# A two-layer attention and expert kernel: one order of attention groups for all engines, local layer in blocks of 32 queries

## The chip, the core and the metric

The kernel runs on one core of a Trainium2 chip. The metric is the device time in microseconds of one execution, as the median of several runs.

## What is computed

The input is 4 sequences of 512 tokens with 128 features. Two attention layers with 16 query heads of 8 features and 4 key heads follow each other: a global one (causal) and a local one, in which a query sees the 32 keys up to its own. Then come a layer norm, a router that picks 2 of 8 experts for each token, the experts, and a second layer norm. Cut to what matters:

```python
x = x + global_latent_attn(rmsnorm(x, norm1_w), ...)     # causal, 4 x 512 tokens
x = x + local_gqa_attn(rmsnorm(x, norm2_w), ...)         # mask = (diff >= 0) & (diff < 32)
x = layernorm(hidden + x)
# router: top 2 of 8; expert e: silu(x @ gw.T) * (x @ uw.T) @ dw.T, times a mean weight of e
x = layernorm(x + experts(x))
# in each attention: q, k rotated (rope), divided by their rms per head,
# probs = softmax(where(mask, q @ k.T / sqrt(8), -1e30)); out = probs @ v
```

## The kernel before

Each engine has its own program, and semaphores tie them together. The four sequences are taken as two passes (`it`) of two halves (`u`). `b = 2 * it + u` names a sequence.

Each sequence and layer is **prepared** first: `project` (L571) makes queries, keys and values on TensorE, ScalarE copies them to `raw` (L902) and squares them, VectorE rotates them and forms mean squares (L1109 to L1124), ScalarE and VectorE form inverse roots, `scale` (L1133 to L1153) splits queries and keys into two f16 terms each (`qk16`) and scales the values, and `turn_queries` and `turn_keys` (L586, L596) transpose them. `copy_heads` and `copy_queries` bring them to `qT` and `kT1` or `kT2`. A head's four terms of 8 features fill 32 rows, so four key heads lie on the 128 rows.

The **global layer** has 20 groups of 1024 score columns for a sequence. Two groups, heads 0 and 1 and then heads 2 and 3, form a quad, and there are 10 quads. `score` (L615) multiplies 128 keys (32 rows by 128 columns of the array) with up to 512 queries. `parts1(k)` names the parts: five quads have 1, 2, 1, 2 and 2 of them, with 512 query columns in sum for each head. Each part begins with a 128 by 128 triangle. ScalarE takes the exponential of a whole group (L952) into one of six buffers `probs`. GpSimd zeroes what lies above the diagonal (`affine_select`, L504), and `value1` (L635) multiplies with the values two quads later, in four column tiles of 32 that write the four heads' rows of `ps_o`. `ps_s` holds two groups.

The **local layer** has 8 groups for a sequence: 64 queries against 128 keys (64 of them before the block), all 16 heads in 4 matmuls. The mask is added by a matmul of the identity with a bias table (L619), and the score goes on top (L621). Keys are kept spread over four zero-filled planes `kT2[:, j]`. `value2` (L651) comes three groups later.

Between the layers stand `turn_outputs` (L695), `normalise` (L1175 to L1193), `turn_normalised` (L703), `copy_outputs`, `project_outputs` (L711), `residual1` (L1199), `turn_x2` (L557), and, at the end of a sequence, `finish` (the same steps for the local layer, then `residual2` with the layer norm) and `route` (`turn_x1` L719, `router_logits` L727, `choose`, `ranks` L737, `place`, then 8 scatters by GpSimd, L514).

The order of attention stages is G0, G1, L0, L1, G2, G3, L2, L3 (G global, L local, the number is the sequence). Each stage is a loop over groups, and the side work is hung beside it by tables of steps such as `BESIDE_01 = (1, 3, 6, 6, 8, 14, 20, 22)`. TensorE and ScalarE follow these tables; VectorE has a list of calls of its own order, and GpSimd a third (all selects of two sequences, then scatters). `x_in`, `xT`, `qT` and others have two buffers, one for each half, and both layers share them.

Then follow a table of tiles, 39 expert tiles (L838, L847 on TensorE), and the final sum and layer norm.

Of the kernel before, what the change touches and what calls it, by code (L numbers as in the profile page):

```python
# [39 lines left out]
P = 128  # L40
D = 128
# [19 lines left out]
PAD = 64  # L61
BLK = 64
MB = S // BLK
# [8 lines left out]
GROUPS = (20, MB)  # L72
QUADS = GROUPS[0] // 2
UNITS = (QUADS, MB)
# [13 lines left out]
def window_bias():  # L88

    key = np.arange(P)[:, None] - BLK  # L90
    diff = np.arange(BLK)[None, :] - key
    block = np.where((diff >= 0) & (diff < WIN), 0.0, MASKED).astype(np.float16)
    return np.ascontiguousarray(np.broadcast_to(block[:, None, :], (P, REP, BLK)).reshape(P, REP * BLK))
# [85 lines left out]
def block_program(nc: bass.Bass, x_tok, x_feat, w_qkv1, w_kv_down_t, w_kv_up, w_qkv2, wo, norm_w,  # L179
# [4 lines left out]
    with ExitStack() as ctx:  # L184
# [10 lines left out]


# [4 lines left out]
        window_sb = sb("window_sb", [P, REP * BLK], F16)  # L201
# [17 lines left out]
        x_in = [sb(f"x_in{u}", [P, QT, D]) for u in range(HALVES)]  # L219
        xT = [[sb(f"xT{l}_{u}", [P, S]) for u in range(HALVES)] for l in range(2)]  # L220
# [13 lines left out]
        rot = sb("rot", [P, QT, NH, HD])  # L234
        qk16 = [sb(f"qk16_{u}", [P, QT, NH, TERMS, HD], F16) for u in range(HALVES)]
        qT = [sb(f"qT{u}", [P, REP, S], F16) for u in range(HALVES)]
        kT1 = [sb(f"kT1_{u}", [P, S], F16) for u in range(HALVES)]
        kT2 = [sb(f"kT2_{u}", [P, KVH, PAD + S], F16) for u in range(HALVES)]
        v1 = [sb(f"v1_{u}", [P, QT, KVH, 2, HW]) for u in range(HALVES)]
        v2 = [sb(f"v2_{u}", [P, MB, KVH, HW]) for u in range(HALVES)]  # L240
        PN = 6
        probs = [sb(f"probs{n}", [P, 1024]) for n in range(PN)]
        o_sb = [[sb(f"o_sb{l}_{n}", [P, S]) for n in range((2, QT)[l])] for l in range(2)]
        rden = sb("rden", [P, QT * H])
        on = sb("on", [P, QT, D])
        oT = sb("oT", [P, S])
# [23 lines left out]
        x_loaded = [Event(sem(f"x_loaded{u}"), 32) for u in range(HALVES)]  # L270
        qkv_ready = events("qkv_ready", 2, 2)
        raw_ready = events("raw_ready", 2, 2)
        sq_ready = events("sq_ready", 2, 2)
        arg_ready = events("arg_ready", 1, 1, start=1)
        ln_ready = events("ln_ready", 1, 1)
        guess_ready = events("guess_ready", 1, 1)
        inv_ready = events("inv_ready", 1, 1)
        v_ready = events("v_ready", 1, 1, start=1)
        split_ready = events("split_ready", 1, 1, start=1)
        turned = events("turned", 3, 3)  # L280
        qT_a = events("qT_a", 1, 1)
        qT_b = events("qT_b", 1, 1)
        kT_ready = events("kT_ready", 1, 1)
        scores = Event(sem("scores"), 2 * sum(GROUPS))
        exped = Event(sem("exped"), 2 * sum(GROUPS), start=1)
        masked = [Event(sem(f"masked{u}"), GROUPS[0]) for u in range(HALVES)]
        pv = Event(sem("pv"), 2 * sum(UNITS), start=1)

        o_out = [[Event(sem(f"o_out{l}_{u}"), (2, QT)[l], start=l) for u in range(HALVES)] for l in range(2)]

        o_turned = [[Event(sem(f"o_turned{l}_{u}"), (2, QT)[l], start=l) for u in range(HALVES)] for l in range(2)]
        on_part = events("on_part", 2, 4)
# [27 lines left out]


        first = {(0, 0): 0, (0, 1): GROUPS[0], (1, 0): 2 * GROUPS[0], (1, 1): 2 * GROUPS[0] + GROUPS[1]}
        first_unit = {(0, 0): 0, (0, 1): UNITS[0], (1, 0): 2 * UNITS[0], (1, 1): 2 * UNITS[0] + UNITS[1]}
        LAG = 3
        LAG_QUADS = 2
# [54 lines left out]
        def diagonals(g, k):  # L380

            step, width = ((512, P), (512, 2 * P), (256, P))[(0, 1, 0, 1, 2)[k % 5]]
            tri = probs[g % PN][:, :].rearrange("p (h n) -> p h n", n=step)[:, :, 0:width]
            return tri, [[0, 1024 // step], [0, width // P], [1, P]]
# [1127 lines left out]
```

## Time and profile before

| | |
|---|---|
| median of 3 runs | 438.19 us (432.74, 438.19, 438.34) |
| profiled execution | 434.97 us |
| its span, first to last instruction | 433.2 us |
| TensorE, VectorE, ScalarE, GpSimd busy | 307.0, 223.4, 197.3, 133.0 us |
| TensorE's mean granted clock | 0.899 |
| exponentials of the attention (L952) | 112 |

The span and the rows below are those of the profiled execution. Its own time is 1.8 us above its span. PE is TensorE, PEld its weight loads, DVE VectorE, ACT ScalarE and POOL GpSimd. A timeline row has start, duration, engine, line, operation, output and inputs, the tile of the array in rows and columns, the shape, the count, and in brackets the idle time before it with what ended it. Ends of matmuls are modelled; f32 matmuls appear as two instructions each.

### The profile page before, as it was taken

What the parts mean: (1) busy time and instruction counts of PE and PEld (TensorE: products, weight loads), DVE (VectorE), ACT (ScalarE), POOL (GpSimd) and SP (SyncE); (2) the same over time, 40 slices, a digit from 0 to 9 for tenths busy, and PEclk for the clock granted to TensorE, in tenths of its full rate; (3) what the DMA queues carried; (4) which work ended last, traced back from release to release, by engine and by line L of the source; (5) the groups of instructions that cost most, each with busy time, mean ns of one, the idle gap of its engine ahead of it and who ended that gap; (6) DMA issues with size and microseconds to landing.
All of it is one profiled execution on the core that took longest, in us unless ns stands there. A gap on an engine that the chain in (4) does not pass through costs nothing. (4 is left out here: it accounts for less than half of the span.)

```text
span 433.2 us, 8796 instructions
## 1 busy us (share of the span) xinstructions
PE 307.0 (71%) x2759; PEld 219.9 (51%) x2760; DVE 223.4 (52%) x673; ACT 197.3 (46%) x303; POOL 133.0 (31%) x178
## 2 busy tenths in 40 slices
PE   3179887786876886796887843039999999999400
PEld 2132442554544244433645432029999999999300
DVE  3845338565754646768473565703444444343265
ACT  3089798464655962695754611012332233222103
POOL 9025336000001621247730060701323333333220
PEclk9999999999996887799989995559999999999755
DMA  7999910010000000000100010266877777773053
GB/s 191 254 320 263 201 50 0 2 50 0 2 2 1 2 0 2 1 2 21 58 25 2 2 37 12 55 221 189 232 234 236 221 217 233 215 225 120 27 193 97
DMA packets 39598, 45.63 MB, mean 105 GB/s; under 512 B 3473, under 2 KB 32705, under 8 KB 39441
## 3 DMA queue, kind: packets, MB, share of 16 engines
q1 hardware_dynamic: 36640, 37.88, 32.0%
q0 software_dynamic: 2640, 7.25, 4.7%
q8 instruction: 17, 0.28, 0.3%
q10 hardware_dynamic: 288, 0.11, 0.1%
q14 instruction: 13, 0.10, 0.1%
HBM read 30.21 MB, written 15.03 MB: 104 GB/s over the span
## 5 line engine op out<-in xcount | busy, mean ns | idle before, releaser
L952 ACT ACTIVATE probs<-ps_s 128x1024 f32<-128x1024 f32 x112 | 109.5, 1025 | 38.1 <-PE ps_s L621 20.1
L504 POOL TENSOR_SCALAR_AFFINE_SELECT probs<-probs 128x512 f32<-128x512 f32 (+1 forms) x80 | 50.9, 640 | 131.2 <-ACT probs L952 130.5
L838 PE MATMUL ps_s<-by_sin,staged 128*128 128x128 f32 x624 | 78.3, 280 | 0.0
L838 PEld LDWEIGHTS ps_s<-by_sin,staged 128*128 128x128 f32 x624 | 74.9, 197 | 0.1
L532 POOL DMA_INDIRECT expert_rows<-by_sin,idu x39 | 37.3, 957 | 89.9 <-DVE by_sin L1402 73.0
L1038 ACT ACTIVATE probs<-ps_s 128x512 f32<-128x512 f32 x39 | 23.3, 597 | 64.6 <-PE ps_s L838 64.6
L514 POOL DMA_INDIRECT routed_rows<-x,slot x32 | 31.7, 990 | 49.2 <-issue 49.2
L635 PE MATMUL ps_o<-probs,v 128*32 128x256 f32 (+3 forms) x512 | 46.2, 473 | 0.9 <-POOL probs L504 0.9
L847 PE MATMUL ps_w<-mlp_down_sb,probs 128*128 x312 | 42.5, 279 | 2.3 <-DVE by_sin L1402 2.0
L1392 DVE TENSOR_TENSOR probs<-probs,ps_s 128x512 f32<-128x512 f32 x39 | 26.8, 687 | 30.7 <-PE ps_s L838 30.6
L847 PEld LDWEIGHTS ps_w<-mlp_down_sb,probs 128*128 128x128 f32 x312 | 37.8, 191 | 4.7 <-issue 4.3
L615 PE MATMUL ps_s<-qT,kT 32*128 32x384 f16 (+3 forms) x256 | 31.3, 334 | 11.0 <-ACT probs L952 9.3
L619 PE MATMUL ps_s<-window_sb,half_sb 128*128 128x256 f16 x128 | 30.0, 275 | 11.0 <-ACT probs L952 5.9
L615 PEld LDWEIGHTS ps_s<-qT,kT 32*128 32x128 f16 x256 | 8.0, 95 | 45.8 <-ACT probs L952 36.4
L621 PE MATMUL ps_s<-qT,kT 128*128 128x256 f16 x128 | 29.9, 274 | 0.0
L1044 ACT COPY by_sin<-ps_w 128x128 f32<-128x128 f32 x39 | 10.4, 267 | 35.2 <-PE ps_w L854 19.5
L1402 DVE TENSOR_SCALAR by_sin<-ps_w,mean_w 128x128 f32<-128x128 f32 x39 | 13.7, 350 | 23.7 <-issue 17.2
L619 PEld LDWEIGHTS ps_s<-window_sb,half_sb 128*128 128x128 f16 x128 | 12.5, 98 | 20.6 <-issue 11.9
L1396 DVE SCALAR_TENSOR_TENSOR idu<-by_cos,te_order 128x1 uint32<-128x1 f32 x39 | 8.4, 218 | 24.7 <-DMA expert_rows<-by_sin,idu 15.5
L651 PE MATMUL ps_o<-probs,v 128*32 128x256 f32 x256 | 20.3, 405 | 0.0
L695 PE MATMUL ps_w<-eye_sb,o_sb 128*128 128x128 f32 x96 | 14.6, 302 | 7.7 <-DVE on L1193 5.4
L586 PE MATMUL ps_w<-half_sb,qk 128*128 128x128 f16 x128 | 9.7, 236 | 13.8 <-issue 13.8
(190 smaller groups left out, 413.6 us busy)
## 6 DMA issues: line engine op xcount, KB each, us to landing
staged<-in_experts SPq DMA_DIRECT2D x39, 512.0 KB, 3.6
routed_rows<-pad_rows SPq DMA_DIRECT2D x8, 1122.0 KB, 14.6
by_cos<-routed_rows SPq DMA_DIRECT2D x39, 66.0 KB, 2.0
mlp_down_sb<-in_down_t POOLq DMA_DIRECT2D x1, 2048.0 KB, 13.1
v<-expert_rows SPq DMA_DIRECT2D x4, 512.0 KB, 5.7
x_in<-in_x_tok SPq DMA_DIRECT2D x4, 256.0 KB, 2.8
xT<-in_x_feat SPq DMA_DIRECT2D x4, 256.0 KB, 3.7
expert_rows<-by_sin,idu POOLq DMA_INDIRECT x39
```

What stands on the lines that cost most here:

```text
L504: nc.gpsimd.affine_select(out=tri, in_=tri, compare_op=ALU.is_ge, fill=0.0, base=0, pattern=pattern, channel_multiplier=-1).then_inc(maske ...
L514: nc.gpsimd.indirect_dma_start(rows, bass.IndirectOffsetOnAxis(ap=slot[u][:, k, t:t + 1], axis=0), x1[it * HALVES + u][:, t, :], None).the ...
L532: nc.gpsimd.indirect_dma_start(parts, bass.IndirectOffsetOnAxis(ap=idu[n][:, 0:1], axis=0), ys[n % 2], None).then_inc(placed[n % 2], 16)
L615: last = nc.tensor.matmul(ps_s[:, g % 2, 512 * h + off:512 * h + off + width], kT1[u][rows_j, P * kt:P * kt + P], qT[u][rows_j, c, P * kt: ...
L619: nc.tensor.matmul(ps_s[:, g % 2, 256 * j:256 * j + 256], eye16, window_sb[:, 0:REP * BLK], start=True, stop=False)
L621: last = nc.tensor.matmul(ps_s[:, g % 2, 256 * j:256 * j + 256], kT2[u][:, j, BLK * n:BLK * n + P], qT[u][:, :, BLK * n:BLK * n + BLK], st ...
L635: last = nc.tensor.matmul(ps_o[32 * j:32 * j + HW, bank, P * kt:S], v1[u][:, kt, j, c % 2, :], probs[(g + j // 2) % PN][:, col:col + width ...
L838: last = nc.tensor.matmul(ps_s[:, turn % 2, col:col + P], staged[turn][:, col:col + P], xsT[turn % 2], start=True, stop=True)
L847: last = nc.tensor.matmul(ps_w[:, 1, 0:D], hid[n][:, P * f:P * f + P], mlp_down_sb[:, bass.ds(e * (FC * D) + f * D, D)], start=(f == 0), s ...
L952: nc.scalar.activation(probs[g % PN][:, :], ps_s[:, g % 2, :], ACT.Exp, scale=SCALE).then_inc(exped.sem, 1)
L1038: nc.scalar.activation(sg[n], ps_s[:, n, 0:F], ACT.Silu).then_inc(silu_ready, 1)
L1392: nc.vector.tensor_tensor(hid[n], sg[n], ps_s[:, n, F:2 * F], ALU.mult).then_inc(hid_ready, 1)
```

## The change

1. **One order.** `TIMELINE` lists 60 slots for all engines: G0 (10 quads), G1 (10), L0 (2), G2 (10), L1 (2), G3 (10), L2 (2), 5 empty, L3 (2), 7 empty. The local layer of a sequence now stands behind the next sequence's global one. Side work is called at half slots `n`, by tables per sequence (`FIRST`, `SECOND`, `FINISH`, `ROUTE`) that TensorE, ScalarE and VectorE all follow. A value product comes two slots after its quad's scores in both layers.
2. **Local layer in blocks of 32 queries against 64 keys.** Four groups for a sequence instead of eight (16 exponentials fewer in all). One matmul adds the mask to 64 key rows and 512 columns, and four score matmuls of 128 columns follow, for each of two heads and two halves of the rows. Keys no longer lie in four planes. Values are kept in two shifts (`v2[:, 2, ...]`), with sums in two places.
3. **Triangles as a bias on TensorE.** After each part of a global score, four matmuls of 32 rows by 32 columns add -30000 above the diagonal. GpSimd's selects and the semaphore `masked` are gone, so a value product waits for the exponential.
4. **Buffers.** `x_in` and `xT[0]` have one buffer per sequence, all loaded at the start on SP's queue ahead of the padding of the routed rows; `qT`, `kT`, `rot`, `on` and `oT` have one per layer. GpSimd waits for all four sequences' tokens before it loads the down weights. The memsets of keys and values differ, and two of the copies in `scale` become one.

```diff
+QUADS = (10, 2)
+LAG = 2
+TIMELINE = ([(0, 0, k) for k in range(10)] + [(0, 1, k) for k in range(10)] + [(1, 0, k) for k in range(2)]
+            + [(0, 2, k) for k in range(10)] + [(1, 1, k) for k in range(2)]
+            + [(0, 3, k) for k in range(10)] + [(1, 2, k) for k in range(2)] + [None] * 5
+            + [(1, 3, k) for k in range(2)] + [None] * 7)
...
-            for it in range(PASSES - 1):
-
-                for u in range(HALVES):
-                    sp.wait_ge(x_used[u].sem, x_used[u].at(it, 1))
-                    load_tokens(it + 1, u)
-
...
-                    pool.wait_ge(exped.sem, exped.at(it, g + 1))
-                    pool.sem_inc(pool_passed, 1)
-                    tri, pattern = diagonals(g, n // 2)
-                    nc.gpsimd.affine_select(out=tri, in_=tri, compare_op=ALU.is_ge, fill=0.0, base=0,
-                                            pattern=pattern, channel_multiplier=-1).then_inc(masked[u].sem, 1)
...
+            def score(n):
+                l, b, k = ORDER[n // 2]
...
+                pe.wait_ge(exped.sem, exped.at(0, max(n - 1, 0)))
+                for h in range(2):
+                    j = 2 * (n % 2) + h
+                    rows_j = slice(HW * j, HW * j + HW)
                     if l == 0:
+                        for kt, c, off, width in parts1(k):
+                            nc.tensor.matmul(ps_s[:, n % 2, 512 * h + off:512 * h + off + width],
+                                             kT[0][u][rows_j, PAD + P * kt:PAD + P * kt + P], qT[0][u][rows_j, c, P * kt:S], start=True, stop=False, skip_group_check=True)
+                            for part in range(4):
+                                keys = slice(PAD * part, PAD * part + PAD)
+                                last = nc.tensor.matmul(ps_s[keys, n % 2, 512 * h + off:512 * h + off + P], eye16[rows_j, rows_j],
+                                                        window_sb[rows_j, HALF + P * part:HALF + P * part + P],
+                                                        start=False, stop=(part == 3), skip_group_check=True)
                     else:
+                        each_query = eye16[rows_j, rows_j].unsqueeze(1).broadcast_to((HW, 512 // PAD, PAD))
+                        for half_no in range(2):
+                            keys = slice(HALF * half_no, HALF * half_no + HALF)
+                            nc.tensor.matmul(ps_s[keys, n % 2, 512 * h:512 * h + 512], window_sb[rows_j, 0:HALF], each_query,
+                                             start=True, stop=False, skip_group_check=True)
+                            for piece in range(4):
+                                t, par = 2 * k + piece // 2, piece % 2
+                                at = P * t + HALF * half_no + PAD * par
+                                col = 512 * h + P * piece
+                                last = nc.tensor.matmul(ps_s[keys, n % 2, col:col + P], kT[1][u][rows_j, at:at + HALF],
+                                                        qT[1][u][rows_j, :, at:at + PAD], start=False, stop=(piece == 3),
+                                                        skip_group_check=True)
+                last.then_inc(scores, 1)
...
+                    for piece in range(4):
+                        for j in range(KVH):
+                            col = 512 * (j % 2) + P * piece
+                            last = nc.tensor.matmul(ps_o[32 * j:32 * j + HW, bank, P * piece:P * piece + P],
+                                                    v2[u][:, piece % 2, 2 * k + piece // 2, j, :],
+                                                    probs[(2 * q + j // 2) % PN][:, col:col + P], start=True, stop=True, skip_group_check=True)
...
+            for i, quad in enumerate(TIMELINE):
+                if quad is not None:
+                    score(2 * quads_to[quad] - 2)
+                for work in beside:
+                    work(2 * i)
+                if quad is not None:
+                    score(2 * quads_to[quad] - 1)
+                if i >= LAG and TIMELINE[i - LAG] is not None:
+                    value(quads_to[TIMELINE[i - LAG]] - 1)
+                for work in beside:
+                    work(2 * i + 1)
...
+FIRST = {1: (0, 5, 12, 14), 2: (20, 24, 28, 29), 3: (44, 48, 53, 54)}
+SECOND = {0: (15, 24, 26, 28, 29, 31, 34, 38, 39), 1: (35, 48, 50, 53, 54, 56, 59, 62, 63),
+          2: (59, 72, 74, 76, 77, 79, 82, 86, 87), 3: (83, 92, 93, 94, 95, 96, 98, 100, 101)}
+FINISH = {0: (46, 48, 58, 60, 61, 64), 1: (70, 72, 78, 80, 81, 84), 2: (94, 95, 97, 98, 99, 102), 3: (108, 110, 111, 112, 113, 114)}
+ROUTE = {0: (67, 70), 1: (88, 90), 2: (104, 106), 3: (115, 116)}
```

## Rows read from the trace of the kernel before

**Rows 1.** The page, part 1: busy us, share of the span, instructions.

```profile
PE 307.0 (71%) x2759; PEld 219.9 (51%) x2760; DVE 223.4 (52%) x673; ACT 197.3 (46%) x303; POOL 133.0 (31%) x178
```

**Rows 2.** Stretches: length, busy us of PE, PEld, DVE, ACT, POOL, clock, DMA.

```profile
22.70:46.10 23.40, 20.12 (x176) 7.69 (x176) 10.95 (x22) 20.22 (x25) 10.78 (x18) 1.00 1.18 291
46.10:79.90 33.80, 26.63 (x293) 11.49 (x292) 18.72 (x37) 25.81 (x32) 14.18 (x22) 1.00 0.26 61
79.90:103.70 23.80, 18.26 (x182) 12.23 (x181) 14.79 (x35) 14.84 (x21) 0.00 (x0) 1.00 0.08 23
103.70:133.00 29.30, 21.24 (x201) 15.01 (x199) 16.33 (x55) 15.15 (x23) 0.42 (x1) 0.96 0.01 1
133.00:172.50 39.50, 29.79 (x261) 14.27 (x260) 21.76 (x76) 24.97 (x33) 13.01 (x20) 0.80 0.00 1
172.50:205.00 32.50, 25.13 (x252) 11.70 (x253) 24.06 (x65) 22.73 (x29) 16.22 (x23) 0.91 0.03 8
205.00:230.00 25.00, 19.81 (x183) 12.87 (x182) 15.18 (x35) 15.05 (x21) 12.28 (x13) 0.93 0.11 36
230.00:251.30 21.30, 18.43 (x181) 12.42 (x178) 9.95 (x53) 11.12 (x16) 0.12 (x1) 1.00 0.01 2
251.30:288.70 37.40, 6.83 (x42) 5.51 (x40) 18.79 (x95) 3.66 (x7) 15.62 (x16) 0.62 0.27 90
```

**Rows 3.** Last value product (timeline of TensorE), and a step of the chain.

```profile
250.67 0.64 PE L651 MATMUL ps_o<-probs,v 128*32 128x256 f32 x8
...
280.12 4.25 DMA routed_rows<-x,slot
```

**Rows 4.** Timeline of TensorE, at 206 us and at 229.7 us.

```profile
206.06 1.09 PE L695 MATMUL ps_w<-eye_sb,o_sb 128*128 128x128 f32 x8 [0.21 <-DVE o_sb L1175]
...
229.75 0.27 PE L619 MATMUL ps_s<-window_sb,half_sb 128*128 128x256 f16 x1 [1.50 <-DVE kT L1165]
```

**Rows 5.** Timeline of TensorE in the first global stage.

```profile
29.32 0.60 PE L615 MATMUL ps_s<-qT,kT 32*128 32x512 f16 x2 [0.31 <-ACT probs L952]
...
41.23 0.39 PE L615 MATMUL ps_s<-qT,kT 32*128 32x512 f16 x2 [0.20 <-ACT probs L952]
41.55 1.06 PE L635 MATMUL ps_o<-probs,v 128*32 128x512 f32 x8
42.54 0.91 PE L615 MATMUL ps_s<-qT,kT 32*128 32x128 f16 x8
```

**Rows 6.** Timeline of TensorE in a local stage, from 118.7 us.

```profile
118.67 0.27 PE L619 MATMUL ps_s<-window_sb,half_sb 128*128 128x256 f16 x1
118.77 0.27 PE L621 MATMUL ps_s<-qT,kT 128*128 128x256 f16 x1
118.98 0.64 PE L651 MATMUL ps_o<-probs,v 128*32 128x256 f32 x8
119.55 0.56 PE L586 MATMUL ps_w<-half_sb,qk 128*128 128x128 f16 x7
```

**Rows 7.** Timeline of TensorE from 124.3 us.

```profile
124.34 0.83 PE L711 MATMUL ps_w<-wo_sb,oT 128*128 128x128 f32 x6
125.11 1.27 PE L651 MATMUL ps_o<-probs,v 128*32 128x256 f32 x17
```

**Rows 8.** Groups by shape before 290 us: busy us, mean ns, idle before.

```profile
L571 PE MATMUL ps_w<-wqkv,xT 128*128 128x192 f32 x64 | 16.5, 415 | 3.5 <-DMA xT<-in_x_feat 2.1 <-DVE on L1193 1.4
...
L737 PE MATMUL ps_w<-sel,half_sb 128*128 128x40 f16 x20 | 1.2, 187 | 4.4 <-DVE sel L1257 4.4
...
L952 ACT ACTIVATE probs<-ps_s 128x1024 f32<-128x1024 f32 x112 | 109.5, 1025 | 38.1 <-PE ps_s L621 20.1 <-PE ps_s L615 17.6
...
L504 POOL TENSOR_SCALAR_AFFINE_SELECT probs<-probs 128x512 f32<-128x512 f32 x48 | 35.1, 733 | 36.8 <-ACT probs L952 36.4
```

**Rows 9.** Timeline of all engines in the routing tail.

```profile
261.38 1.11 PE L719 MATMUL ps_w<-eye_sb,x 128*128 128x128 f32 x4 [5.08 <-DVE x L1229]
...
268.13 0.19 DVE L1257 TENSOR_TENSOR sel<-sel 128x32 f16<-128x32 f32 x1
```

More of the change, by code:

```diff
@@ L688, in turn_outputs @@
+                last.then_inc(pv.sem, 1)
+                if ends:
+                    o[bank].lend(o_out[l][u], it, (k // 5 if l == 0 else k) + 1)
+                    uses[0] += 1
+            def turn_outputs(it, l, u):
+                for n in range(2):
                     pe.wait_ge(o_out[l][u].sem, o_out[l][u].at(it, (2, n + 1)[l]))
-                    w[n % 2].wait_free(pe)
+                    w[n].wait_free(pe)
                     for k in range(4):
@@ L1220, in residual2, with first_result @@
                 tell(dve, nc.vector.scalar_tensor_tensor(out=var, in0=gap, scalar=0.25, in1=var, op0=ALU.mult, op1=ALU.add), zarg_ready[u], it, 1)
+            def first_result(chain, it, u):
+                mean, gap, var, root = (ln_s[:, n, :] for n in range(4))
                 dve.wait_ge(zguess_ready[u].sem, zguess_ready[u].at(it, 1))
@@ new lines, in finish, with work, route @@
+            def finish(b, steps):
+                it, u = divmod(b, HALVES)
+                def work(n):
+                    if n == steps[2]:
+                        normalise(chain, it, 1, u)
+                    if n == steps[4]:
+                        residual2(chain, it, u)
+                    if n == steps[5]:
+                        first_result(chain, it, u)
+                return work
+            def route(b, steps):
+                it, u = divmod(b, HALVES)
+                def work(n):
+                    if n == steps[0]:
+                        take_logits(chain, it, u)
+                        choose(chain, it, u)
+                    if n == steps[1]:
+                        take_ranks(chain, it, u)
+                        place(chain, it, u)
+                        add_weights(chain, it, u)
+                return work
@@ L1343, in _ @@
+            beside = ([second_layer(b, SECOND[b]) for b in range(B)] + [first_layer(b, FIRST[b]) for b in range(1, B)]
+                      + [finish(b, FINISH[b]) for b in range(B)] + [route(b, ROUTE[b]) for b in range(B)])
+            for n in range(len(ALONE)):
+                first_layer(0, ALONE)(n)
+            for n in range(2 * len(TIMELINE)):
+                for work in beside:
+                    work(n)
             after_loop = chain.base + chain.n
```

605 lines of the change are left out of this document (235 added, 370 removed).

## The prediction

> **What bounds the kernel now.** I read the page first. TensorE is the busiest engine, 71% of the span, ScalarE has 46% [rows 1]. A mean over the span says little, so I cut the span where the kernel changes its task. The reader should see four global stages (23.4, 33.8, 39.5 and 32.5 us, 129 in all), four local ones (23.8, 29.3, 25.0 and 21.3 us, 99 in all), and a routing tail of 37.4 us [rows 2]; experts and the end follow. The attention stages run from 22.7 to 251.3 us: 228.6 us. The diff leaves the routing tail, the experts and the end as they are but for their buffers. The chain that ended last runs, behind the last value product (L651 at 250.67), through the last scatter's landing [rows 3]; these start from the last local value product, so whatever the attention stages gain or lose comes out whole at the end. I therefore forecast one number, the time of that last product, now 251.3 us.
>
> In a well filled global stage ScalarE works through exponentials back to back, 112 in 109.5 us [rows 8], and TensorE waits for them: the score at 41.23 starts after an idle time whose releaser is the exponential of L952 [rows 5]. So now ScalarE sets a quad (two groups) at 2.0 us. The local stages and the seams are set by chains over all engines: from L695 of sequence 3 to its first local score take 206.06 to 229.75, 23.7 us [rows 4].
>
> **What TensorE pays per shape.** This decides the case. A matmul's modelled end lies some 0.16 us behind its last column: L621 lasts 0.27 us but the next starts 0.10 to 0.11 us after it, for 256 columns [rows 6]. So a f16 column costs 0.42 ns and 128 columns 0.055 us. Where the next matmul has another tile shape, it starts 0.21 us after L621's start instead of 0.11 (L621 to L651, 128*128 to 128*32), and 0.07 us ahead of L651's modelled end on the way back (L651 to L586), not 0.16 [rows 6]. The same 0.07 stands between L635 (128*32) and L615 (32*128), both ways [rows 5]. Every change of tile shape that I found costs 0.10 us more than no change, whether rows or columns of the tile change, and L711 to L651, both f32, shows that the type isn't the reason: L711's six instructions last 0.83 us from 124.34, L651 starts at 125.11, 0.06 ahead of their end [rows 7]. The Trainium skill (TensorEngine Tiling (Array Packing), Key Properties) says that changing the tiling mode drains the engine, and with that the trace agrees for the pairs it holds.
>
> **The change part by part.**
>
> 1. Triangles as a bias on TensorE. GpSimd's 80 selects go, the 48 larger ones 0.73 us each [rows 8]; GpSimd has idle time, they delay only a value product that comes two quads later, so I give their removal nothing. In their place each part of a score and each of its two heads gets four matmuls of 32 rows, 32 columns, 128 moving columns. A group of heads has 1.6 parts on average (1, 2, 1, 2, 2 in five quads), so 3.2 pairs of part and head; the 80 groups have 256 pairs. The order within a pair is one 32*128 matmul, then four 32*32. The next head's 32*128 follows. Price of a pair: into the small shape 0.10, the four, if beside each other as L651's four column tiles are (eight instructions of 256 columns take 0.57 us to the next start [rows 6], where even f16 ones in a row would take 0.88), 0.055 and 0.015 of issue, and back 0.10: 0.27 us. The streams of 512 columns for each of two heads no longer overlap, since the biases of the first head stand between them: 0.43 us. A group costs 0.43 + 3.2 x 0.27 = 1.29 us; now it is 0.32 us, L615 at 41.23 to L635 at 41.55 [rows 5]. No row shows a step from 32*128 to 32*32. Bounds: 0 if that step is free, 0.10 for each of 512 steps, 51 us. I take 0.10, as both a change of rows alone and one of columns alone cost it, and I keep both ends. The value product of a quad stays at 1.0 us (41.55 to 42.54) [rows 5]. A global quad is 2 x 1.29 + 1.0 = 3.6 us of TensorE against 2.0 us of ScalarE: TensorE becomes the bound of all forty, 143 us (now 2 x 0.32 + 1.0, 66 us).
>
> 2. Local layer in blocks of 32. Eight groups a sequence become four, 112 exponentials become 96, 16 x 0.98 = 16 us off ScalarE [rows 8]; TensorE is no longer waiting for it, so this buys nothing by itself. A new group has, for each of two heads and two halves, a 512-column bias and four 128-column scores in one shape, 4 x (0.21 + 4 x 0.055), less 0.05 where halves overlap, 1.55 us; the value product of a quad is four pieces of two f32 passes, about 1.06 us. A quad is 2 x 1.55 + 0.1 + 1.06 = 4.3 us, so 8.5 us a sequence; now 8 x (0.87 + 0.1 + 0.57) = 12 us (eight starts 0.11 apart, then L651) [rows 6]. Eight copies of local outputs on ScalarE and twelve of 16 small copies of keys on VectorE go too, beside TensorE.
>
> 3. TensorE's side work. The ten groups L571, L695, L586, L711, L703, L727, L719, L596, L557 and L737 hold 72.5 us; their first and last are in [rows 8]. About 12.7 us of them lie before the first score and behind the last value product, and 32 of L695's 96 instructions go, 4.9 us. 55 us stay, 13 of them in part 5's chain: 42 us.
>
> 4. One common order, values two quads behind, buffers per layer and per sequence. It takes away waits at seams where VectorE serves another order than TensorE. Each moved step brings its ScalarE and VectorE part in the same slot; a slot is now 3.6 us, so the VectorE chains between two steps are covered. Two more token loads (four issues) stand ahead of the padding on SP's queue; the first scatter that needs it is over 100 us later, so nothing. GpSimd's load of the down weights waits for all tokens and is needed behind the attention: nothing. The scatters of early sequences no longer stand behind selects on GpSimd; only the last one's counts at the end. Without these covers it would be those four issues. Waits that stay: for stalls between slots and for a slower TensorE at the start (at 29.32 two L615 of 512 columns take 0.60, at 41.23 they take 0.39 us [rows 5], though the clock shown for the stretch is 1.00 [rows 2]) I allow 10 us, between 0 and the 50 us that TensorE now waits (228.6 less 66 + 49 + 64 of work), nearer to the low end because TensorE is now the scarce engine.
>
> 5. The last sequence. Its global values end with the third local layer's quads; then comes the chain of 23.7 us [rows 4] with nothing but sequence 2's finish in it. Then its four local scores; in their second slot stands sequence 2's routing, on which the first value product now queues: 4.65 of scores, 7.0 from turning x1 to the selection on VectorE (261.38 to 268.32 in the tail) [rows 9], 0.5 for ranks, 2.1 of values, 14 us.
>
> **Sum.** 143 + 25.5 (three local sequences) + 42 + 10 + 24 + 14 = 258.5, say 260 us in place of 228.6: the last value product at 283 us, 31 to 32 us later. The profiled execution took 434.97 us around a span of 433.2; 434.97 + 32 = 467. It lies within the three runs shown (432.74 to 438.34, median 438.19), so I add 1: **468 us**.
>
> **Rivals.**
> *The step to 32*32 is free* (faster). For it: no row shows that pair, and both are four-row-group shapes. Then a pair costs 0.07, a group 0.65, a quad 2.4 us; the sum is 96 + 25.5 + 42 + 10 + 38 = 211, last value 234, time 434.97 - 17 = 418. Against it: L621 to L651 changes only columns and costs 0.10. It decides at 0.04 us a step: below that the change gains. Chance 0.14.
> *Only one of the two steps costs*: 26 us less than forecast, 442. A shape-wide wait seen on both ways in rows 5 and 6 speaks against it. Chance 0.10.
> *The four biases don't run beside each other* (slower still). 256 x 3 x 0.055 = 42 us more, 510. Four column tiles over the same rows do in rows 6. The Trainium skill (TensorE: Matmul & The Clock Gate, on small tiles) says that row and column tiles compose, which is against this rival. Chance 0.04.
> *The common order doesn't remove waits* (the change doesn't do what it says): TensorE keeps 50 us of waiting, 40 above the forecast: 508. In-order engines with one fixed list can do that, but long slots cover the chains. Chance 0.04.
> The forecast case, 0.68, has its own range of 455 to 490.
>
> **How the numbers follow.** Two per cent (429 and 447) is about what this measurement can tell from no change. Slower: 0.68 + 0.04 + 0.04 and a third of the second rival, 0.79. Same: most of the second and a little of the first, 0.10. Faster: the first, 0.11. The range 420 to 492 takes in the lower reach of the forecast case, the second rival and about half of the first; it leaves out the rest of that and the last two.
>
> **What would show it.** In the profile after: TensorE's starts of the new bias, 0.1 us and more behind the start plus stream of the score; some 1.3 us from a global group's first matmul to the next group's; exponentials of global quads spaced 1.8 us with ScalarE idle on TensorE; last local value near 283 us; 37 us and 121 us stages unchanged. I am wrong if global groups take 0.65 us, if a common cause moves the expert stage, or if the last local layer starts right behind the third.

## The result, and where the time went

The changed kernel takes 567.0 us (median of 4 runs, 563.26 to 569.34), the kernel before beside it 438.26 us (4 runs): ratio 1.297, 95% interval 1.284 to 1.310. I had forecast 468 us with a range of 420 to 492. The sign was right; the loss was over four times the one forecast. In what follows, ratios and their intervals leave out runs more than 1.5% above the fastest of their kernel, while medians take in all runs.

First the page of the changed kernel: busy time by engine, the clock in 40 slices, and four of its groups. They answer to [rows 1, 8].

```profile
PE 464.7 (83%) x3815; PEld 291.8 (52%) x3816; DVE 207.0 (37%) x649; ACT 184.0 (33%) x279; POOL 79.8 (14%) x102
...
PEclk9555555585555565556569557556559999999975
...
L892 ACT ACTIVATE probs<-ps_s 128x1024 f32<-128x1024 f32 x96 | 98.2, 1024 | 175.3 <-PE ps_s L592 134.8
L588 PE MATMUL ps_s<-qT,kT 32*128 32x128 f16 (+3 forms) x256 | 105.2, 411 | 0.7 <-ACT qT L874 0.7
L626 PE MATMUL ps_o<-probs,v 128*32 128x256 f32 (+3 forms) x512 | 73.3, 704 | 0.0
L592 PE MATMUL ps_s<-window_sb,half_sb 32*32 32x128 f16 x1024 | 71.8, 271 | 0.0
```

TensorE is now at work 83% of the span, and the exponentials (L892) wait 134.8 us for L592, the new bias. That much I had forecast. The line PEclk I had not: the clock granted to TensorE is near half through nearly all of the attention. The same stretch by stretch, in the columns of [rows 2]: the first sequence's global stage, the second's (both cut some 2 us late), then all up to the last scores of the third local layer, from there to the last value product, and the routing tail.

```profile
22.70:80.80 58.10, 58.10 (x455) 21.06 (x454) 10.08 (x23) 24.12 (x28) 0.00 (x0) 0.53 0.65 159
80.80:150.80 70.00, 68.60 (x543) 31.32 (x545) 24.06 (x56) 28.89 (x37) 0.00 (x0) 0.57 0.00 1
150.80:330.10 179.30, 173.43 (x1445) 88.54 (x1441) 57.61 (x182) 69.16 (x89) 7.76 (x8) 0.57 0.01 4
330.10:381.20 51.10, 37.19 (x339) 28.43 (x338) 26.93 (x100) 14.37 (x24) 8.79 (x10) 0.57 0.04 12
381.20:418.60 37.40, 8.03 (x40) 6.49 (x39) 17.78 (x85) 3.66 (x7) 14.64 (x15) 0.55 0.26 87
```

In the first stretch TensorE is busy all 58.10 us without a pause, and the clock is 0.53 of full, that is 1.2 GHz for most of it. Before, the first global stage lasted 23.4 us, with 1.00 shown for it [rows 2]. That 1.00 is not the whole truth: the clock records of that trace begin only at 35.0 us, and what lies ahead of the first record is shown as 1.00. The value products of the kernel before tell the clock there:

```profile
30.77 1.94 PE L635 MATMUL ps_o<-probs,v 128*32 128x512 f32 x8
...
35.60 1.06 PE L635 MATMUL ps_o<-probs,v 128*32 128x512 f32 x8
```

So the kernel before was slow up to some 35 us too, and fast from there to 130.6 us, where the changed kernel stays slow from 30.6 to 112.6 us. The timeline of TensorE in the changed kernel shows both prices, at the slow clock (42 to 53 us) and in one of the few stretches at the fast one (112.6 to 119.4 us), and then the end:

```profile
42.14 0.39 PE L588 MATMUL ps_s<-qT,kT 32*128 32x256 f16 x1
42.46 0.29 PE L592 MATMUL ps_s<-window_sb,half_sb 32*32 32x128 f16 x4
42.69 0.39 PE L588 MATMUL ps_s<-qT,kT 32*128 32x256 f16 x1
...
46.49 1.94 PE L626 MATMUL ps_o<-probs,v 128*32 128x512 f32 x8
48.36 0.60 PE L588 MATMUL ps_s<-qT,kT 32*128 32x512 f16 x1
...
53.25 0.28 PE L588 MATMUL ps_s<-qT,kT 32*128 32x128 f16 x1
...
112.90 0.28 PE L588 MATMUL ps_s<-qT,kT 32*128 32x256 f16 x1
113.11 0.23 PE L592 MATMUL ps_s<-window_sb,half_sb 32*32 32x128 f16 x4
113.28 0.28 PE L588 MATMUL ps_s<-qT,kT 32*128 32x256 f16 x1
...
335.33 1.97 PE L652 MATMUL ps_w<-eye_sb,o_sb 128*128 128x128 f32 x8 [0.89 <-DVE o_sb L1112]
...
354.57 1.11 PE L663 MATMUL ps_w<-eye_sb,on 128*128 128x128 f32 x4 [5.58 <-DVE on L1129]
...
364.54 0.60 PE L599 MATMUL ps_s<-half_sb,window_sb 32*64 32x512 f16 x1 [0.72 <-DVE kT L1107]
...
377.56 3.64 PE L634 MATMUL ps_o<-probs,v 128*32 128x128 f32 x64
...
392.32 1.11 PE L679 MATMUL ps_w<-eye_sb,x 128*128 128x128 f32 x4 [5.00 <-DVE x L1167]
```

A score of 256 columns with its four biases takes 113.28 - 112.90 = 0.38 us at the fast clock: 0.107 of score columns and 0.27 for the biases and the two changes of shape, what I had forecast. At the slow clock the same pair takes 42.69 - 42.14 = 0.55 us. A value product takes 1.94 us where it took 1.06 [rows 5]. A global quad whose heads have two parts takes 48.36 - 42.14 = 6.2 us, and one with a single part 53.25 - 48.36 = 4.9 us. My terms give 4.0 and 2.9 us for these two, 3.6 us on average. The last value product (L634, the counterpart of L651 in [rows 3]) ends near 381.2 us; I had said 283, before it was 251.3. Behind it nothing changed: the counterpart of the landing in [rows 3], from the chain, is

```profile
411.10 4.18 DMA routed_rows<-x,slot
```

so 381.2 to 415.3 us is 34 us, 251.3 to 284.4 us was 33, and the wait for x in the routing tail is 5.00 us where it was 5.08 [rows 9]. The whole loss lies in the attention stages, as forecast: 130 us instead of 32.

### The profile page after: what moved, and what is told of

Its sections match the earlier page's. It is cut to its first block, busy times and chain, and to the rows that moved or that the text cites. A ratio compares the mean times of both kernels' runs of the same rounds, so it can differ in the third digit from the quotient of the medians.

```text
span 561.4 us, 10674 instructions
## 1 busy us (share of the span) xinstructions
PE 464.7 (83%) x3815; PEld 291.8 (52%) x3816; DVE 207.0 (37%) x649; ACT 184.0 (33%) x279; POOL 79.8 (14%) x102
## 4 chain that ended last, share of the span: by engine, by line
PE 77%; issue 6%; DVE 6%; DMA 5%; ACT 2%; POOL 2%; SPq 1%; DVEq 0%; ACTq 0%; POOLq 0%
PE ps_s L588 15%; PE ps_o L626 13%; PE ps_s L796 11%; PE ps_s L592 9%; PE ps_w L805 6%; PE ps_s L605 4%; PE ps_w L547 4%; PE ps_o L634 3%; PE ps_w L562 2%; PE ps_w L652 2%; PE ps_w L671 2%; POOL routed_rows L497 2%; PE ps_s L599 2%; DMA expert_rows<-by_sin,idu 2%; PE ps_w L663 1%
## 5 line engine op out<-in xcount | busy, mean ns | idle before, releaser
L892 ACT ACTIVATE probs<-ps_s 128x1024 f32<-128x1024 f32 x96 | 98.2, 1024 | 175.3 <-PE ps_s L592 134.8
L588 PE MATMUL ps_s<-qT,kT 32*128 32x128 f16 (+3 forms) x256 | 105.2, 411 | 0.7 <-ACT qT L874 0.7
L626 PE MATMUL ps_o<-probs,v 128*32 128x256 f32 (+3 forms) x512 | 73.3, 704 | 0.0
L592 PE MATMUL ps_s<-window_sb,half_sb 32*32 32x128 f16 x1024 | 71.8, 271 | 0.0
L592 PEld LDWEIGHTS ps_s<-window_sb,half_sb 32*32 32x32 f16 x1024 | 26.9, 95 | 63.1 <-issue 55.9
L588 PEld LDWEIGHTS ps_s<-qT,kT 32*128 32x128 f16 x256 | 24.9, 97 | 62.6 <-ACT probs L892 29.7
L599 PE MATMUL ps_s<-half_sb,window_sb 32*64 32x512 f16 x64 | 29.6, 628 | 2.9 <-DVE kT L1107 2.9
L605 PE MATMUL ps_s<-qT,kT 32*64 32x128 f16 x256 | 29.7, 309 | 0.0
L605 PEld LDWEIGHTS ps_s<-qT,kT 32*64 32x64 f16 x256 | 26.1, 166 | 5.1 <-issue 2.5
L547 PE MATMUL ps_w<-wqkv,xT 128*128 128x192 f32 x64 | 20.4, 490 | 2.8 <-DMA xT<-in_x_feat 2.0
L626 PEld LDWEIGHTS ps_o<-probs,v 128*32 128x32 f32 x512 | 16.6, 146 | 8.4 <-issue 4.2
```

What stands on the lines that cost most here:

```text
L547: last = nc.tensor.matmul(ps_w[:, n, 256 * t:256 * t + QKV], (xT[0][HALVES * it + u], xT[1][u])[l][:, P * tile:P * tile + P], wqkv[:, l, : ...
L588: nc.tensor.matmul(ps_s[:, n % 2, 512 * h + off:512 * h + off + width], kT[0][u][rows_j, PAD + P * kt:PAD + P * kt + P], qT[0][u][rows_j, ...
L592: last = nc.tensor.matmul(ps_s[keys, n % 2, 512 * h + off:512 * h + off + P], eye16[rows_j, rows_j], window_sb[rows_j, HALF + P * part:HAL ...
L599: nc.tensor.matmul(ps_s[keys, n % 2, 512 * h:512 * h + 512], window_sb[rows_j, 0:HALF], each_query, start=True, stop=False, skip_group_che ...
L605: last = nc.tensor.matmul(ps_s[keys, n % 2, col:col + P], kT[1][u][rows_j, at:at + HALF], qT[1][u][rows_j, :, at:at + PAD], start=False, s ...
L626: last = nc.tensor.matmul(ps_o[32 * j:32 * j + HW, bank, P * kt:S], v1[u][:, kt, j, c % 2, :], probs[(2 * q + j // 2) % PN][:, col:col + w ...
```

## Experiments

All times are medians beside the kernel before on the same chip (435.8 to 438.8 us); a ratio has its 95% interval. The main theory was that the changes of tile shape are the cause, by their own time and by a slow clock. The rivals were the added columns, heads that can't run beside each other, the short products as such, the common order, and the chain at the end. Each expectation says what its letters stand for.

### One part alone, and one part undone

**e6: the triangles alone, in the kernel before.** Its order, local layer and buffers stay.

```diff
-for kt, c, off, width in parts1(n // 2):
-    for h in range(2):
-        matmul(score of head h, 32*128)
+for h in range(2):
+    for kt, c, off, width in parts1(n // 2):
+        matmul(score of head h, 32*128, stop=False)
+        for part in range(4):
+            matmul(bias, 32*32, 128 columns)
```

> The kernel before with the triangles alone changed: selects on GpSimd gone, four 32*32 bias matmuls behind each part and head of a global score, head after head. The old order, old local layer and old buffers stay. If the triangles carry the loss: 530 to 550 us, mean clock near 0.67. If the loss needs the new order: under 480 us.

567.7 us, ratio 1.301 (1.281 to 1.320): as slow as the whole change.

**e3: the triangles back on GpSimd, all else as changed**, but for the two heads, which take turns again (e9 below: their order alone changes nothing).

```diff
-            for part in range(4): matmul(bias ...)
+    # GpSimd: affine_select(out=tri, in_=tri, ...) on each group, values wait for it
```

> The changed kernel with the triangles back on GpSimd as selects of the probabilities, no bias on TensorE in the global layer; order, local layer and buffers as changed. Both theories: the clock returns, groups of 0.32 us, ScalarE sets a quad at 2.0 us again, 395 to 415 us. If the common order or the local layer were what slows the kernel, it stays above 450 us.

451.29 us, ratio 1.031 (1.019 to 1.044). So the triangles are worth 116 us there and 129 us in the kernel before. The common order with the local blocks and the buffers is not free either: 13 to 15 us slower, where I had expected 395 to 415 us. In its timeline of TensorE and of VectorE:

```profile
55.28 1.97 PE L672 MATMUL ps_w<-eye_sb,o_sb 128*128 128x128 f32 x8 [2.19 <-DVE o_sb L1132]
57.18 0.61 PE L603 MATMUL ps_s<-qT,kT 32*128 32x512 f16 x2
```

```profile
49.78 0.82 DVE L1071 TENSOR_TENSOR by_cos<-raw,rope_sb 128x640 f32<-128x640 f32 x1 [6.91 <-ACT raw L880]
...
54.54 0.69 DVE L1132 COPY o_sb<-ps_o 128x512 f32<-128x512 f32 x1
```

VectorE first rotates a later sequence's queries (49.78 to 54.5), since the common order puts them first, and TensorE waits 2.19 us for the copy behind them. From 55.0 to 65.2 us the granted clock is 0.5: two scores of 512 columns take 0.61 us at 57.18, 0.39 us at 52.71.

**e12: e3 with those VectorE steps behind the copies.**

```diff
-FIRST = {1: (0, 5, 12, 14), 2: (20, 24, 28, 29), 3: (44, 48, 53, 54)}
+FIRST = {1: (0, 5, 12, 14), 2: (20, 26, 28, 29), 3: (44, 50, 53, 54)}
-if n == steps[0]:                       # VectorE
+if n == {1: 0, 2: 25, 3: 49}.get(b, 0):
```

> The changed kernel with the triangles back on GpSimd (as in the run that took 451 us), and VectorE's first steps of sequences 2 and 3 (rotation and mean squares) put behind its copies of the global outputs of the sequence before, one slot later; ScalarE's root for them two slots later. If the wait of TensorE for those copies (2.19 us at 55.28) and the slow clock behind it (0.5 to 65.2 us) come from VectorE's order, the stretch after the first stage is 3 to 8 us shorter, the same once more two stages later: 437 to 447 us, ratio 1.00 to 1.02. If the clock falls anyway, 448 to 453.

458.92 us, ratio 1.050 (1.041 to 1.059), above both figures of the expectation. A miss, as the timelines of TensorE and of VectorE show:

```profile
53.51 1.09 PE L672 MATMUL ps_w<-eye_sb,o_sb 128*128 128x128 f32 x8 [0.56 <-DVE o_sb L1132]
...
66.21 2.12 PE L575 MATMUL ps_w<-half_sb,qk 128*128 128x128 f16 x16 [6.65 <-issue]
```

```profile
65.92 0.19 DVE L1102 COPY qk<-qk 128x128 f16<-128x128 f16 x1
```

The wait for the copy shrank from 2.19 to 0.56 us, but the later sequence's queries are now late: TensorE stands still for 6.65 us ahead of turning them at 66.21 (the profile names no releaser; VectorE's last step for them, L1102, ends at 66.11). The wait only changed its place. **e8** (e3 with the third sequence's local layer three slots later, its finish and routing steps with it) tested the chain at the end:

```diff
-+ [(0, 3, k) for k in range(10)] + [(1, 2, k) for k in range(2)] + [None] * 5
++ [(0, 3, k) for k in range(10)] + [None] * 3 + [(1, 2, k) for k in range(2)] + [None] * 2
```

> The select version (451 us) with the third local layer three slots later, behind the last global values, so that the chain to the last local layer starts ahead of it; finish and routing steps of that sequence move with it. If that chain standing alone at the end is what the common order costs: 12 to 18 us less, 433 to 439 us. If the order costs through TensorE waiting for VectorE inside the global stages: within 5 us of 451.

457.42 us, ratio 1.045 (1.032 to 1.058), no gain over e3, so the chain is not the cost; it lies just outside the other expectation (within 5 us of 451) too.

The trace of e3 tells where its time went, though not why. I count each product of TensorE from its start to the next one's, less the idle time, from the first score to the last value product: 243 us in e3, 228.6 us before. The new local layer takes 42 us (before 50), so it isn't the loss. Global products take 82 us (73), the side work 64.5 us (56.5), and waits 54 us (48), at a mean granted clock of 0.74 against 0.94 (the first 12 us have no clock record in either). The larger part of the loss is thus the same or less work at the slow clock. What lowers the clock there stays open.

### Fewer changes of shape, the same bias

**e1: all scores of both heads first, then all biases** (two changes a group in place of 4 or 8). **e2: the biases as 32*128 products of a shifted identity, behind all scores as in e1, heads taking turns, no change of shape.** In both, the score of a group's second part now stands between the first part's score and its bias, and both leave out part of the computation, 0.05 of the result in size. My reading, which no run isolates, is that the first part's bias then replaces its score in place of adding to it. The instructions and their number are as they would be. **e5: the same 32*128 biases in the changed kernel's order, head after head**; this one computes everything.

```diff
 # e1: for both parts and heads the scores, then
-    matmul(ps_s[keys], eye16[rows_j, rows_j], bias)      # 32*32 behind each score
+    matmul(ps_s[keys], eye16[rows_j, rows_j], bias)      # 32*32 behind all scores
 # e2 and e5
-    matmul(ps_s[keys], eye16[rows_j, rows_j], bias)
+    matmul(ps_s[:], window_sb[rows_j, at:at + P], bias)  # 32*128
```

> Same instructions as the changed kernel, but in a global group all score matmuls of both heads come first and all triangle biases after them: 2 changes of tile shape a group instead of 6.4. Theory A (changes of tile shape drain the array, and the idle array gets the slow clock): a global group takes 0.21 + 0.10 + 3.2 x 0.07 + 0.10, about 0.65 us, the granted clock in the global stages returns to near 1.0, time 410 to 430 us. Theory B (the small 32*32 matmuls as such keep the clock low, whatever their order): granted clock stays near 0.5, a group costs about 1.0 us, time 480 to 510 us.

> The triangles are still added on TensorE, by as many matmuls (1024 of 128 columns), but each in the shape of the score (32 rows by 128 columns of the array), with a shifted identity, the two heads side by side: no change of shape inside a group. Theory A: clock near 1.0, a group about 0.21 + 1.6 x 4 x 0.055 + 0.10 = 0.66 us, time 410 to 430 us. Theory B (the bias matmuls as such): the clock stays low, 480 us or more.

> The changed kernel with one thing altered: each triangle bias matmul covers 32 rows by 128 columns of the array (a shifted identity) instead of 32 by 32. Count, order and columns streamed stay: one head after the other, four biases behind each part. Theory A (changes of tile shape lower the granted clock): mean clock above 0.75, time 470 to 500 us, though the four biases of a part no longer run beside each other (0.22 instead of 0.07 us). Theory B (the many matmuls, or heads that no longer overlap): clock near 0.66, time 560 us or more.

e1 463.89 us, ratio 1.060 (1.050 to 1.070); e2 462.97 us, 1.052 (1.041 to 1.064). Both take back 103 to 104 of the 129 us while every bias column is still there, in e2 on four times as many of the array's columns: the columns are not the cause. Both lie between my two expectations (410 to 430, and 480 us or more), and their mean granted clocks, 0.79 and 0.80, are that of e3 (0.79), not near 1.0. But e5, without any change of shape, takes 527.18 us (2 runs, 520.01 and 534.36), again between its two expectations. Windows of e2, then of e5 (its run of 534.36):

```profile
30.00:50.00 20.00, 19.37 (x339) 10.57 (x336) 7.50 (x19) 15.44 (x18) 0.00 (x0) 1.00 1.19 271
50.00:70.00 20.00, 18.11 (x300) 11.73 (x298) 12.18 (x28) 14.53 (x20) 0.00 (x0) 1.00 0.30 67
```

```profile
30.00:50.00 20.00, 19.61 (x171) 10.87 (x168) 5.54 (x16) 9.43 (x11) 0.00 (x0) 0.50 1.23 275
50.00:70.00 20.00, 20.00 (x173) 12.24 (x171) 1.71 (x3) 7.16 (x7) 0.00 (x0) 0.50 0.32 71
```

The same products in another order: busy times are alike, the clock is 1.00 in one and 0.50 in the other, and e5 does half the matmuls in the same time. (The clock records of e2 begin at 36.0 us. Its value product at 32.6 us took 1.94 us, so it was slow up to there; from 36.0 it is fast until 104.3 us. e5 is slow from 30.1 to 108.6 us.) **e11** puts e2's turn-taking into the kernel before, with each part's biases right behind its scores, so that all is computed:

> The kernel before with the triangles as a bias on TensorE in 32x128 products and the two heads taking turns in scores and biases: no change of shape, no head after head; the whole result of the reference is computed. Nothing waits for GpSimd. Both theories: no long slow stretches. TensorE gets 8 products of 128 columns a part, two beside each other, 0.2 to 0.25 us a part at the fast clock, 0.7 to 0.8 us a group on top of about 1.6 where ScalarE needs 0.99: 445 to 470 us, as the changed kernel with wide biases took 463. A theory in which the extra columns themselves keep the slow clock gives 500 or more.

457.26 us (2 runs, 452.94 and 461.58): 15 to 23 us slower than before, with nothing to wait for on GpSimd. So of the versions that compute everything, none with the triangles on TensorE is as fast as GpSimd's selects.

### The change of shape by itself

**e7** is the kernel before with heads one after the other and, behind each part and head, one 32*32 product of 4 columns of zeros. **e4** puts the same product behind each part and head in e3, where the heads take turns. **e9** has only the order of heads. **e13** is e7 with that product in the shape of the scores, 32*128. **e14** has four of them. **e10** keeps heads side by side and puts three small products behind each part: 32*32, 32*128, 32*32, as many changes as in e7. All keep the triangles on GpSimd and compute everything.

```diff
 for h in range(2):                      # e9: this order alone
     for kt, c, off, width in parts1(n // 2):
         matmul(score, 32*128)
+        matmul(ps_s[0:32, .. off:off + 4], eye16[rows_j, rows_j], zeros)   # e7, e4
+        matmul(ps_s[:, .. off:off + 4], eye16[rows_j, 0:P], zeros)         # e13; x4 in e14
```

> As the select version, but behind each part and head of a score stands one 32*32 matmul of 4 columns that adds zero: the changed kernel's 512 changes of tile shape with nearly no work in them. Theory A: the clock falls to near 0.5 in the global stages and the time is over 480 us. Theory B: the clock stays near 1.0, a pair costs 0.2 us and its heads come one after the other, a global quad about 3.2 us, 440 to 455 us.

> The kernel before, selects kept, with one 32*32 matmul of 4 columns (adds zero) behind each part and head of a global score. Theory A: clock near 0.7, 510 to 530 us. Theory B (only the streamed bias work costs): clock near 0.9 and under 460 us.

> The kernel before with one edit: in each group of global scores the loop over heads is the outer one, so the score products of the second head follow all of the first, where before the two heads took turns and ran beside each other on different row groups of the array. Triangles stay on GpSimd, no shape changes. Theory A (the changes of tile shape keep TensorE at its slow clock): next to nothing happens but the lost overlap of two heads, some 0.1 to 0.2 us a group or 8 to 16 us of TensorE in 80 groups, part of it hidden behind ScalarE: 440 to 455 us, granted clock in the attention stages as before. Theory C (products of one 32-row group at a time, head after head, keep the slow clock): 480 us or more, granted clock 0.5 through most of the global stages.

> The kernel before with the two heads of a group still side by side, and behind each part three products of 4 columns with zeros: 32x32 for the first head, 32x128, 32x32 for the second head. That gives four changes of shape for each part and two heads, as many as the changed kernel has, with almost no columns. Triangles stay on GpSimd. Theory A: the clock falls as in the kernel before with small 32x32 products behind each head: 520 to 550 us. Theory C (the heads one after the other are needed as well): four changes a part cost 0.4 to 0.5 us at the fast clock, 1.3 to 1.6 us a group on a TensorE that had slack of about 0.4: 450 to 490 us, and granted clock above that of the run with heads one after the other.

> The kernel before with heads one after the other and one product of 4 columns with zeros behind each part and head, as in the run that took 542 us, but of tile shape 32x128, the shape of the scores themselves: the same number of instructions and weight loads, no change of shape. Triangles stay on GpSimd. Theory A (each change of shape empties the array, and that keeps the slow clock): 438 to 450 us. Theory D (it is the small product with a weight load of its own that costs and slows, whatever its shape): 500 to 550 us.

> The same with four such 32x128 products of 4 columns behind each part and head: as many instructions and weight loads as the changed kernel's biases have, 4 in a row on one row group, without their columns and without a change of shape. Theory A: some 0.02 to 0.05 us for each, 0.5 to 1.2 us a group, 450 to 490 us. Theory D, or a theory in which many short products in a row keep the slow clock (which would explain why the wide biases with heads one after the other took 527 us without a change of shape): 510 us or more, granted clock 0.5 through the global stages. If it is below 490, the 527 us came from the columns of the biases.

| kernel | us | ratio (95%) |
|---|---|---|
| e9, heads in a row | 437.45 | 0.999 (0.993 to 1.005) |
| e13, and a 32*128 product | 437.67 | 1.008 (1.002 to 1.015) |
| e7, the same product 32*32 | 542.28 | 1.242 (1.225 to 1.260) |
| e4, the product of e7 in e3 | 540.49 | 2 runs, 536.38 and 544.59 |
| e10, heads side by side, as many changes | 517.0 | 1.180 (1.169 to 1.191) |
| e14, four 32*128 products | 494.09 | 2 runs, 484.71 and 503.47 |
| e6, the whole bias | 567.7 | 1.301 (1.281 to 1.320) |

e7 and e13 differ in nothing but the shape of 256 products of 4 columns, and are 105 us apart. Timeline of e7, then of e13, each in quads of two parts (L618 the scores, L641 and L642 the values):

```profile
41.11 0.39 PE L618 MATMUL ps_s<-qT,kT 32*128 32x256 f16 x1
41.43 0.18 PE L620 MATMUL ps_s<-window_sb,half_sb 32*32 32x4 f16 x1
41.55 0.39 PE L618 MATMUL ps_s<-qT,kT 32*128 32x256 f16 x1
...
44.58 1.94 PE L641 MATMUL ps_o<-probs,v 128*32 128x512 f32 x8
46.45 0.60 PE L618 MATMUL ps_s<-qT,kT 32*128 32x512 f16 x1
```

```profile
42.48 0.24 PE L618 MATMUL ps_s<-qT,kT 32*128 32x128 f16 x2
42.55 0.18 PE L621 MATMUL ps_s<-window_sb,half_sb 32*128 32x4 f16 x2
42.58 0.33 PE L618 MATMUL ps_s<-qT,kT 32*128 32x384 f16 x2
42.74 0.17 PE L621 MATMUL ps_s<-window_sb,half_sb 32*128 32x4 f16 x2
...
43.35 1.07 PE L642 MATMUL ps_o<-probs,v 128*32 128x128 f32 x16
```

The stretch ahead of the value product holds in both eight scores, 256 columns each on average, and eight small products. In e13 they take 43.35 - 42.48 = 0.87 us: two heads start together (x2 in 0.24 us) even though the second head's stands behind all of the first's in the kernel's list; it lies on other rows of the array. In e7 they take 44.58 - 41.11 = 3.47 us: each score starts only when the small product is through. That is 8 x 0.213 us of columns at 1.2 GHz and 16 changes of 0.11 us, the four columns of each small product among them. (The clock records of e6 and e7 begin only at 74 and 67 us; that TensorE was slow earlier is seen in the 0.60 us of a score of 512 columns at 46.45, which takes 0.38 or 0.39 us at the fast clock. Those of e13 begin at 34.8 us.) The values then take 1.87 us in e7 and 1.01 us in e13.

e10 shows that lost overlap isn't needed: its heads run side by side (x2 below), and it is still 18% slower, with a slow clock in most of the first stages. Timeline and windows of e10:

```profile
39.72 0.39 PE L618 MATMUL ps_s<-qT,kT 32*128 32x256 f16 x2
40.04 0.41 PE L624 MATMUL ps_s<-window_sb,half_sb 32*32 32x4 f16 x3
40.39 0.39 PE L618 MATMUL ps_s<-qT,kT 32*128 32x256 f16 x2
```

```profile
30.00:50.00 20.00, 19.51 (x136) 8.23 (x140) 7.13 (x17) 11.14 (x13) 6.36 (x11) 0.51 1.23 276
50.00:70.00 20.00, 19.90 (x176) 10.10 (x168) 3.70 (x8) 9.33 (x10) 4.97 (x9) 0.72 0.05 10
```

e14 hit neither theory cleanly: its runs are 484.71 us, within the 450 to 490 us of one, and 503.47 us, between the two. Windows of e13, then of e14:

```profile
30.00:50.00 20.00, 18.29 (x248) 7.12 (x248) 7.90 (x19) 16.46 (x19) 10.35 (x17) 1.00 1.21 267
50.00:70.00 20.00, 17.09 (x216) 8.34 (x208) 9.13 (x17) 18.18 (x24) 8.52 (x15) 1.00 0.22 56
```

```profile
30.00:50.00 20.00, 19.80 (x225) 9.07 (x224) 6.78 (x17) 11.20 (x13) 6.99 (x12) 0.50 1.23 264
50.00:70.00 20.00, 20.00 (x218) 10.68 (x217) 2.83 (x6) 8.63 (x9) 3.87 (x7) 0.56 0.09 21
```

With four short products a part and head the clock is slow from 30 to 67.5 us, and fast from there to 94.8 us. So a change of shape is enough to lose the fast clock (e7, e10), and not the only way to lose it (e14, e5).

## Why the prediction was wrong

- **What bounds the kernel, and where a gain or loss comes out.** Right. The exponentials wait for L592, the stages behind the last value product kept their length, and so the time of that product (+130 us) gives the result (+129).
- **The price of a pair** (0.27 us at the fast clock). Right to the hundredth, 112.90 to 113.28. The step between 32*128 and 32*32, which no row of before showed, costs 0.107 us; at the slow clock it is 0.11 us (0.55 less 0.213 and 0.107, for two steps). The Trainium skill (TensorEngine Tiling (Array Packing), Key Properties) says that changing the mode drains the engine. In e7 against e13 the trace agrees: 3.47 us against 0.87 us for eight pairs. The rivals "the step is free" and "only one of two steps costs" fall with it. (The quad of the first adds up to 2.3 us by the terms given, not 2.4: 4 us in a case that didn't come.) The four biases do run side by side: 0.23 us for four.
- **The sum for the global quads** (143 us). **This step failed**: each term in it, and those of the values, the local layers and the side work, was a duration from rows at the fast clock. In the changed kernel the first stages ran at 0.53 and 0.57. Counted as for e3 above, from 22.7 to 381.2 us, the global products take 212 us where I had 143 (31 of the 69 missing lie in the value products, whose instructions didn't change), the side work 77 us for 55, and the local layers 48 us for 34; only the waits, 21 us, are below my 26. Together that is 100 us over my sum of 258.5 us, and 98 over the 283 that it was rounded up to. I had the evidence for a second price list: the two scores at 29.32 that took 0.60 us [rows 5]. I put it into part 4 as "a slower TensorE at the start", within an allowance of 10 us, as a thing that passes. The 1.00 that I set against it was the clock shown where no record stood yet.
- **A full engine keeps its clock.** This I took for granted without writing it, and had no rival for it. The Trainium skill (TensorE: Matmul & The Clock Gate, Part 1) says that the slow clock is the default and that activity releases it. As far as the profile's busy time measures activity, the measurement decides otherwise here: busy for 58.10 us of 58.10 and granted 0.53. Ends of matmuls are modelled, so a TensorE that is busy in the profile need not be one whose array streams all the time.
- **The last sequence** (24 + 14 us). Too low: from turning the last global outputs (335.33) to the first score of the last local layer (364.54) it is 29.2 us, with the slow clock in most of it and 5.58 us of waiting for VectorE's `on` at 354.57, and from there to 381.2 us 16.7 us. By itself 8 us of the miss.
- **The common order** (waits almost all gone). e3 shows that it removes no time: without the triangle bias the changed kernel is 3.1% slower than before, with 54 us of waits for 48, although the local layer saves 8 us of TensorE. I gave this rival 0.04 and a price only in addition to the triangles; it holds in kind, and VectorE's order is one of the waits (2.19 us at 55.28). The larger part of the 13 to 15 us lies in products at the slow clock, not in the waits.
- **GpSimd's selects gone** (given nothing). No run isolates what that is worth; in e11, which has none either, TensorE's added products outweigh it.

**The account.** The direction came out for the reason forecast, TensorE as the bound by the changes of shape; the size did not, as the clock was no term. e6 gives the triangles all of the 129 us. e13 to e7 gives the change of shape about 105 of it, e7 to e6 the columns and the other three products 25. Within e7's 3.47 us for eight pairs, half is the changes themselves and half columns at the slow clock on one head's rows at a time. That the order costs 13 us alone and nothing on top of the triangles fits a TensorE that never waits in the first stages, since those waits then cover nothing; no run isolates this.

**Open.** Why TensorE stays at the slow clock. Changes of shape do it (e7, e10, e4), but e5 has none and was slow all the same, while e2, the same products with the heads taking turns, was granted 1.00 from 36.0 to 104.3 us, and so was e11 from 43.7 to 139.3 us. e5 against e2 shows that the order of products alone can decide it, but not by what.

## To carry to other kernels

Before small products are put behind large ones, count the changes of tile shape: 0.11 us each here, and two neighbours that would have overlapped no longer do. Bring products of one shape together (e1: 103 us back, though it doesn't compute everything) or pad them to the neighbours' shape with the heads taking turns (e2, e11). Here even e11 was 15 to 23 us slower than leaving the triangles on a GpSimd that had time for them. Price a stage that will fill TensorE at both clocks, with rows of each: the fast price is a rival there, not a fact.

## Unexpected in the hardware

- TensorE can stay at 1.2 GHz for 82 us in a row (30.6 to 112.6 us of the changed kernel) while the profile shows it busy without a pause (20.00 us in each 20 from 30 to 110).
- 256 products of 4 columns each cost 2 us a kernel in the neighbours' shape (e13) and 104 in another (e7).
- Two heads' products on different rows overlap even with a short product between them in the list, if its shape is theirs (e13, 42.48 to 42.74), so the order of heads alone changes nothing (e9: 0.999).
- A change of shape costs about the same time at both clocks (0.107 and 0.11 us), so it doesn't scale with the array's clock.
- A trace can show a clock of 1.00 where its records haven't begun (35.0 us in the kernel before, 67 us in e7). The duration of a known product tells the clock there: 1.94 or 1.06 us for the same value product.
